# Gate held in the value tile's extra columns, two steps moved from VectorE to GpSimd, and four copies joined into one

### What does this kernel compute?

```python
q, k, v = split_heads(rope(x @ Wq.T)), split_heads(rope(x @ Wk.T)), split_heads(x @ Wv.T)
k_feat, q_feat = elu(k) + 1, elu(q) + 1
memory    = einsum('bhsd,bhse->bhde', k_feat, v)
norm_term = k_feat.sum(axis=2)
mem_out   = einsum('bhsd,bhde->bhse', q_feat, memory) / einsum('bhsd,bhd->bhs', q_feat, norm_term)[..., None]
attn      = softmax(q @ k.T / sqrt(16)) @ v
g         = sigmoid(gate)                       # one number for each head
combined  = g * mem_out + (1 - g) * attn
x = layernorm(x + combined @ Wo.T)
x = layernorm(x + moe(x))                       # 8 experts, top 2, and shared experts
```

### Which lines change?

The columns of ones in V become gate columns: column 16 holds 1 + exp(-gate) and column 17 holds 1 + exp(gate), written once at the start, so that the reciprocal of the product's column already is the gate's share over the sum. The two gate products after the reciprocals go, and with them three small operations on VectorE that made the two shares of the gate. For each group, the four scaled copies out of PSUM become one instruction; the sum with the memory's output goes to GpSimd, and so do the rows of the first layer norm (as a multiplication and an addition), for which VectorE prepares the scale and the shift. The transposes that follow wait for GpSimd's semaphores instead of VectorE's.

```diff
@@ both products with V wait once for the gate columns @@
+                    if b == 0:
+                        pe.wait_ge(gate_columns, 2)
@@ TensorE, "ct" and "xt" @@
-                    after_turn(pe, ("ot", GB * b + GB - 1))
+                    pe.wait_ge(c_sum, GB * (b + 1))
...
-                    pe.wait_ge(normed, b + 1)
+                    pe.wait_ge(normed_attn, b + 1)
@@ ScalarE @@
-                    if name == "mem0" and b == 0:
+                    if name == "gate":
                         act.wait_ge(ld_small, 32)
-                        nc.scalar.activation(gmix[:, 1, :], gmix[:, 0, :], ACT.Exp, scale=-1.0).then_inc(sigm, 1)
+                        for n, sign in enumerate((-1.0, 1.0)):
+                            ins = nc.scalar.activation(gmix[:, 1 + n, :], gmix[:, 0, :], ACT.Exp, scale=sign)
+                        ins.then_inc(gate_exp, 1)
@@ GpSimd @@
+                    if name == "ot":
+                        h0 = (b % GB) * HG
+                        after_turn(pool, ("ot", b))
+                        cv = c_tok[:, :, h0 * D:(h0 + HG) * D]
+                        nc.gpsimd.tensor_tensor(cv, cv, mem_tok[:, b // GB % 2, :, h0 * D:(h0 + HG) * D], ALU.add).then_inc(c_sum, 1)
+                    if name == "ln_apply":
+                        pool.wait_ge(scaled, b + 1)
+                        for t in range(TILES):
+                            row = x_sb[:, b * TILES + t, :]
+                            ins = nc.gpsimd.tensor_scalar(row, row, std[:, 1, t:t + 1], std[:, 2, t:t + 1], ALU.mult, ALU.add)
+                        ins.then_inc(normed_attn, 1)
@@ VectorE, "mem" @@
-                    link(nc.vector.reciprocal(rden[:, 0, :, :], gv[:, :, :, D]))
-                    link(nc.vector.tensor_tensor(rden[:, 1, :, :], rden[:, 0, :, :],
-                                                 gmix[:, 2, :].rearrange("p (c h) -> p c h", c=HC), ALU.mult))
+                    if b >= 2 and n == 0:
+                        dve.wait_ge(c_sum, GB * (b - 1))
+                    link(nc.vector.reciprocal(rden[:, n % 2, :, :], gv[:, :, :, D]))
@@ VectorE, "ot" @@
-                    link(nc.vector.reciprocal(rsum[:, 0, :, :], gv[:, :, :, D]))
-                    link(nc.vector.tensor_tensor(rsum[:, 1, :, :], rsum[:, 0, :, :],
-                                                 gmix[:, 3, h0:h0 + HG].unsqueeze(1).broadcast_to([P, TILES, HG]), ALU.mult))
+                    link(nc.vector.reciprocal(rsum[:, G % 2, :, :], gv[:, :, :, D + 1]))
...
-                    for t in range(TILES):
-                        ins = nc.vector.tensor_tensor(
-                            c_tok[:, t, h0 * D:(h0 + HG) * D].rearrange("p (h d) -> p h d", h=HG),
-                            gv[:, t, :, 0:D], rsum[:, 1, t, :].unsqueeze(2).broadcast_to([P, HG, D]), ALU.mult)
-                    link(ins)
-                    cv = c_tok[:, :, h0 * D:(h0 + HG) * D]
-                    ins = nc.vector.tensor_tensor(cv, cv, mem_tok[:, bb % 2, :, h0 * D:(h0 + HG) * D], ALU.add)
+                    ins = nc.vector.tensor_tensor(c_tok[:, :, h0 * D:(h0 + HG) * D].rearrange("p t (h d) -> p t h d", h=HG),
+                                                  gv[:, :, :, 0:D], rsum[:, G % 2, :, :].unsqueeze(3).broadcast_to([P, TILES, HG, D]), ALU.mult)
@@ VectorE, the gate's columns, once, at the end of the work before the first scores @@
-                        if s == ("mem0", 0):
-                            dve.wait_ge(sigm, 1)
...
+                    if name == "gate":
+                        dve.wait_ge(gate_exp, 1)
+                        dve.wait_ge(init_p, 1)
+                        for n in range(2):
+                            share = gmix[:, 1 + n, :].unsqueeze(1).broadcast_to([P, 2 * TILES, HEADS])
+                            nc.vector.tensor_scalar(v_sb[:, :, :, :, D + n].rearrange("p a t h -> p (a t) h"), share, 1.0, 1e30,
+                                                    ALU.add, ALU.min).then_inc(gate_columns, 1)
@@ VectorE, "ln_apply" @@
-                        normalise(b, b)
+                        dve.wait_ge(std_ready, b + 1)
+                        if b > 0:
+                            dve.wait_ge(normed_attn, b)
+                        link(nc.vector.reciprocal(std[:, 1, :], std[:, 0, :]))
+                        nc.vector.scalar_tensor_tensor(out=std[:, 2, :], in0=mv[:, :, 0], scalar=-1.0, in1=std[:, 1, :],
+                                                       op0=ALU.mult, op1=ALU.mult).then_inc(scaled, 1)
```

More of the change, by code:

```diff
@@ L288, in build_block @@
         ident_sb = sb("ident_sb", [P, P])
-        gmix = sb("gmix", [P, 4, HEADS])
+        gmix = sb("gmix", [P, 3, HEADS])
         eps_sb = sb("eps_sb", [P, 1])
@@ L329, in build_block @@
         mv = sb("mv", [P, TILES, 2])
-        std = sb("std", [P, 2, TILES])
+        std = sb("std", [P, 3, TILES])
         NT = B * TILES
@@ L366, in build_block @@
         mneg_split = sem("mneg_split"); maxed = [sem(f"maxed{r}") for r in range(2)]
-        sigm = sem("sigm"); ones_ready = sem("ones_ready"); init_v = sem("init_v"); init_p = sem("init_p")
+        gate_exp = sem("gate_exp"); gate_columns = sem("gate_columns"); c_sum = sem("c_sum")
+        scaled = sem("scaled"); normed_attn = sem("normed_attn"); ones_ready = sem("ones_ready"); init_v = sem("init_v"); init_p = sem("init_p")
         stats_ready = sem("stats_ready"); std_ready = sem("std_ready"); normed = sem("normed")
@@ L526, in _ @@
                     if m == 0:
-                        after_turn(sp, ("ot", NG - 1))
+                        sp.wait_ge(c_sum, NG)
                         sp.wait_ge(pv_done, NG * TILES)
@@ L534, in _ @@
                 if b > 0 and n % NF == NF - 2:
-                    sp.wait_ge(normed, B + b)
+                    sp.wait_ge(normed, b)
                     sp.dma_start(out[(b - 1) * S:b * S, :].rearrange("(n p) h -> p n h", p=P),
@@ L538, in _ @@
             for n in range((B - 1) * TILES, B * TILES):
-                sp.wait_ge(normed, 2 * B - 1 + n - (B - 1) * TILES + 1)
+                sp.wait_ge(normed, B - 1 + n - (B - 1) * TILES + 1)
                 sp.dma_start(out[n * P:(n + 1) * P, :], x_sb[:, n, :]).then_inc(stored, 16)
@@ L691, in value_product @@
                 if t == 0:
+                    if G == 0:
+                        pe.wait_ge(gate_columns, 2)
                     if G % GB == 0:
@@ L1052, in banked @@
                             mem_tok[:, b % 2, n, c * P:(c + 1) * P].rearrange("p (h d) -> p h d", h=8),
-                            gv[:, c, :, 0:D], rden[:, 1, c, :].unsqueeze(2).broadcast_to([P, 8, D]), ALU.mult)
+                            gv[:, c, :, 0:D], rden[:, n % 2, c, :].unsqueeze(2).broadcast_to([P, 8, D]), ALU.mult)
                 elif kind == "maxt":
@@ L1181, in _ @@
                             dve.wait_ge(ld_late, 16 * 4)
-                        if s == ("mem0", 0):
-                            dve.wait_ge(sigm, 1)
-                            link(nc.vector.tensor_scalar(gmix[:, 2, :], gmix[:, 1, :], 1.0, None, ALU.add))
-                            link(nc.vector.reciprocal(gmix[:, 2, :], gmix[:, 2, :]))
-                            link(nc.vector.tensor_scalar(gmix[:, 3, :], gmix[:, 2, :], -1.0, 1.0, ALU.mult, ALU.add))
                         banked(s)
```

### What did one profiled run look like?

How to read it: one execution, slowest core, us unless ns; L and a number is a source line. 1 busy time by engine, 2 the same in 40 slices (tenths; PEclk the granted TensorE clock), 3 DMA queues, 4 the chain that set the end, 5 groups by cost and what they waited for, 6 DMA issues and landing times.

```text
span 560.1 us, 8503 instructions
## 1 busy us (share of the span) xinstructions
PE 516.2 (92%) x2976; PEld 265.7 (47%) x2976; DVE 393.2 (70%) x798; ACT 307.2 (55%) x537; POOL 190.7 (34%) x182
## 2 busy tenths in 40 slices
PE   5388799889999999997999999989999999999996
PEld 2235244334444434443344245538644854585476
DVE  1689988798998979985997937892375147514743
ACT  0632697568885688864866955650264036403630
POOL 6138642546244472211101022450236024503430
PEclk9779899999999999998998999999999999999999
DMA  5997090701518006184030045230025003400310
GB/s 179 112 120 240 13 103 19 96 4 27 59 30 114 2 3 84 31 107 137 3 129 2 1 143 104 75 86 12 8 88 151 1 20 88 139 1 31 106 43 29
DMA packets 32123, 38.36 MB, mean 68 GB/s; under 512 B 5201, under 2 KB 24625, under 8 KB 32081
## 3 DMA queue, kind: packets, MB, share of 16 engines
q1 hardware_dynamic: 32080, 37.82, 33.5%
HBM read 22.86 MB, written 2.16 MB: 45 GB/s over the span
## 4 chain that ended last, share of the span: by engine, by line
PE 66%; DVE 19%; DMA 6%; issue 3%; SPq 2%; ACT 2%; POOL 1%; ACTq 0%; DVEq 0%
PE bank L682 21%; PE bank L772 13%; DVE mx L1173 7%; PE bank L713 7%; PE bank L697 7%; PE bank L731 6%; PE bank L563 2%; DMA linear<-wgT 2%; DVE rden L1048 2%; SPq L471 2%; PE bank L558 2%; PE bank L645 2%; DMA stack<-work 1%; DMA cw_dram<-feat_q 1%; DVE c_tok L1074 1%
## 5 line engine op out<-in xcount | busy, mean ns | idle before, releaser
L1173 DVE TENSOR_REDUCE mx<-bank 128x1 f32<-128x512 f32 x256 | 162.4, 680 | 28.2 <-PE bank L713 27.9
L841 ACT ACTIVATE probs_w<-bank 128x512 f32<-128x512 f32 x256 | 143.9, 599 | 52.2 <-PE bank L731 51.6
L682 PE MATMUL bank<-xT_sb,work 128*128 128x512 f16 (+1 forms) x672 | 147.0, 379 | 1.2 <-DVE v_sb L1122 1.2
L958 POOL TENSOR_TENSOR stack<-v_sb,stack 128x512 f16<-128x512 f32 (+1 forms) x56 | 68.7, 1233 | 141.5 <-ACT stack L833 141.5
L713 PE MATMUL bank<-stack 96*128 96x512 bf16 x256 | 99.7, 403 | 17.6 <-DMA stack<-work 10.7
L682 PEld LDWEIGHTS bank<-xT_sb,work 128*128 128x128 f16 (+1 forms) x672 | 66.6, 100 | 78.3 <-DVE v_sb L1122 1.7
L731 PE MATMUL bank<-stack 99*128 99x512 bf16 x256 | 97.2, 392 | 6.5 <-ACT probs_w L841 5.8
L817 ACT ACTIVATE v_sb<-bank 128x512 f32<-128x512 f32 (+1 forms) x56 | 33.2, 594 | 93.3 <-PE bank L682 93.2
L772 PE MATMUL bank<-probs_w,stack 128*128 128x256 f16 (+1 forms) x672 | 74.1, 273 | 1.6 <-DVE probs_w L1220 1.6
L772 PEld LDWEIGHTS bank<-probs_w,stack 128*128 128x128 f16 (+1 forms) x672 | 65.4, 97 | 10.6 <-DVE probs_w L1220 2.1
L697 PE MATMUL bank<-probs_w,v_sb 128*32 128x512 f32 x512 | 69.1, 612 | 0.6 <-ACT probs_w L841 0.4
(11 more groups left out here) (131 smaller groups left out, 569.9 us busy)
## 6 DMA issues: line engine op xcount, KB each, us to landing
stack<-work SPq DMA_DIRECT2D x96, 128.0 KB, 5.5
xT_sb<-xT SPq DMA_DIRECT2D x4, 512.0 KB, 7.1
x_sb<-x SPq DMA_DIRECT2D x1, 2048.0 KB, 16.7
mem_tok<-cw_dram SPq DMA_DIRECT2D x8, 256.0 KB, 3.4
v_sb<-cw_dram SPq DMA_DIRECT2D x8, 256.0 KB, 3.3
linear<-wgT SPq DMA_DIRECT2D x1, 1760.0 KB, 12.6
linear<-wuT SPq DMA_DIRECT2D x1, 1760.0 KB, 6.9
linear<-wdT SPq DMA_DIRECT2D x1, 1664.0 KB, 7.3
```

Source lines behind the costliest of these rows:

```text
L682: ins = nc.tensor.matmul(dst[0:R, :], w[:, jw, c, f * P:f * P + R], xpair[b][:, jx, c, :], start=(c == 0 and p == 0), stop=(c == HC - 1 an ...
L841: nc.scalar.activation(probs[:, n % 8, :], banks[score_bank(n)][:, :], ACT.Exp, scale=SCALE)\
L958: nc.gpsimd.tensor_tensor(hid[0:R, n % HRING, 1, :], hfull[n % 2][0:R, :], hid[0:R, n % HRING, 0, :], ALU.subtract).then_inc(hid_low, 1)
L1173: nc.vector.tensor_reduce(mx[:, i % 2, h * TILES + t:h * TILES + t + 1], banks[max_bank(n)][:, :], AX_X, ALU.max)\
```

### What were the times without the change?

| | |
|---|---|
| time, median of 3 runs (lowest, highest) | 559.66 us (558.37, 559.83) |
| profiled execution: its span; its own time | 560.1 us; none is listed beside the span |
| busy share of the span | PE 92%, VectorE 70%, ScalarE 55%, GpSimd 34% |
| 80 to 120 us, busy of 40 us | PE 37.70, VectorE 34.54, ScalarE 27.51, GpSimd 14.41 |
| 120 to 160 us | PE 37.82, VectorE 36.13, ScalarE 32.92, GpSimd 16.28 |
| 200 to 240 us | PE 39.20, VectorE 36.59, ScalarE 34.65, GpSimd 14.47 |
| 400 to 560 us, busy of 160 us | PE 155.84, VectorE 75.97, ScalarE 56.38, GpSimd 49.50 |
| chain that ended last | PE 66%, VectorE 19% (of which line 1173 7%, line 1048 2%, line 1074 1%), DMA 6% |
| one VectorE operation on 128x256 out of PSUM (line 1237) | 412 ns |
| one GpSimd product of a rotation, 128x1024 (line 972) | 2352 ns |

### What happened to the run time?

Faster: a run takes 2.7% less time than it did.

The changed kernel takes 543.82 us (median; 543.22 to 545.92) beside 559.75 us for the kernel before in the same session: a ratio of 0.9728, with a 95% interval from 0.9697 to 0.976, or 15.9 us by the medians. The forecast was 550.7 us, so the direction was right and the gain larger than forecast by about three quarters; the time lies inside the stated range of 541 to 560 us, near its lower end.

A forecast was written before the change was run, and what follows sets the result against it. The prediction took the attention stretch, 40 to 320 us, as the bound, with TensorE about 94% busy and waiting some 13 us for VectorE. Winning two thirds gave 559.7 - 9 = 550.7 us, range 541 to 560.

The forecast's parts named there:

- VectorE loses 39 us of busy time: Attention stretch: gate products, memory sum, 16 row normalisations and joined copies leave VectorE, less 0.6 us new work: 39 us.
- What can be won is the 13 us: Attention stretch, 40 to 320 us: only TensorE's waits for VectorE, about 13 us, can be gained; the rest is hidden.
- two thirds of it: Share of TensorE's 13 us of waits expected as gain, 9 us, since projections and score products keep TensorE full.
- The long mean: Attention stretch on VectorE: a 16-element product noted as stretched, mean 804 ns beside 212 ns, first with 2.0% of chain.
- about 20 us: GpSimd's added work, 16 sums and 16 normalisations of 256 elements, at half of its 1268 ns for 512.
- The way to the other side: Transposes wait for GpSimd inside a 7.2 us rotation; two to three us in most of eight places, 564 us; slower 0.14.

### Why the forecast had the right direction and too small a gain

**The main cause.** In the kernel before, VectorE multiplied the reciprocals of the memory's sums by the gate, 16 times, 128x16 elements, with both operands in SBUF. At ten of these moments GpSimd was inside an operation of its own, seven times a step of a rotation, and VectorE's product was held until that operation ended: 804 ns in the mean where 174 suffice, 2.2 us at the longest, 10.1 us in all, ahead of maxima that TensorE needs. Folding the gate into V's columns removes that product. With the fold alone the kernel gained 11.5 us (548.81 us, ratio 0.9794). With nothing removed, and only that product's operand read from PSUM (it then multiplies the sums instead of their reciprocals), the kernel gained 9.9 us (549.76 us, ratio 0.9823). With such a product, by ones, put back into the changed kernel for each of the 16 memory outputs, 9.3 us of its gain were lost (553.17 us, ratio 0.9895). The cause is shown from both sides, and the price of this product as 7 to 10 us by the last two runs, at an equal clock (below) and by the ratios.

**"VectorE loses 39 us of busy time."** It lost 31.6. The joined copies came out as priced, 424 ns against 412. The normalisation of 16 rows took 7.6 us with it, not 9.1, and the small new operation that prepares its shift cost 2.9 us for four, where 0.6 were allowed for all new work, since it is itself held behind GpSimd (1.28 us at one place beside the 0.15 us reciprocal ahead of it).

**"What can be won is the 13 us" of TensorE's waits for VectorE, and "two thirds of it": the term that was too small.** It gave 9 us; 15.9 were measured. The waits were the right ones, and the forecast reserved too much of them: they fell from 12.9 to 2.3 us, by 10.6, though projections and score products were to keep TensorE full. The rest is a term that the forecast put at nothing, when it took TensorE's work to stay as it was: TensorE's busy time fell by 6.5 us for the same 2976 products, as fewer of them ran at the lower level of its clock (below). With 1.3 us of other idle time these make the 18.4 us between the two profiled executions; of the 15.9 us between the medians the clock makes about 3. (The forecast's busy share of 94% for TensorE in this stretch is 93% by the trace; nothing hangs on it.)

**The long mean was seen but not followed.** The forecast set 804 ns beside 212 ns for the like product and the 2.0% that the first had of the chain, and then treated all of VectorE's time alike. It named the waits, but not what made them; that the change took away the operation that mattered was in that measure luck, as the moves, priced alike, were worth 1.8 us alone. The sum that was missing stood in the trace: 16 x (804 - 174) + 16 x (678 - 424) = 14.1 us of holds, of the gate product and of the sum with the memory's output. With just these holds removed, by operands from PSUM, the kernel gained 12.4 us (547.88 us, ratio 0.9778).

**GpSimd takes "about 20 us" and is "mostly idle".** 21.9 us measured (16 sums of 823 ns, 16 rows of 559 ns). But with only the sum and the first normalisation moved to GpSimd the kernel gained 1.8 us (558.16 us, ratio 0.9967, interval 0.9941 to 0.9994), though VectorE's busy time fell by 13.5 us; with only the joined copies the gain was not clear of noise (559.83 us, ratio 0.9993). Fold, moves and copies, each alone, add up to 11.5 + 1.8 + 0.4 = 13.7 us, beside 15.2 by the ratio, the same within their intervals. Whether the moves are worth more once the held product is gone (the changed kernel is 3.7 us better than the fold alone, by the ratios) is not settled, nor how the 1.8 us divide between sum and normalisation; neither was tried.

**The way to the other side**, transposes that wait for GpSimd inside a rotation, 564 us: it did not come. The trace of the changed kernel lists no wait of TensorE for GpSimd, and the transposes of the sum and of the rows follow without idle time put down to it; with the two moves alone there was one such wait, of 0.5 us. GpSimd's share of the chain that ended last rose from 1% to 4%, most of it two rotations and the step between them from 40 to 61 us, which the change does not touch.

**The clock, which the forecast did not mention.** TensorE's granted clock has two levels here, 2.4 and 1.2 GHz. Worked out from the granted clock of short stretches, and leaving out the first 40 us, the kernel before ran about 14 us at the lower level (0.91 and 0.66 of the full clock from 56 to 64 us, 0.57 and 0.75 from 260 to 270, 0.68 from 295 to 300) and the changed kernel 3.4 (0.75 and 0.91 from 245 to 255). The first of these falls, in the kernel before: two stretches in the usual columns (times of the engines, then the granted clock third from the end), and two score products.

```profile
56.00:60.00 4.00, 1.62 (x7) 0.69 (x5) 3.93 (x9) 0.60 (x1) 3.92 (x3) 0.91 0.00 0
60.00:64.00 4.00, 3.66 (x14) 1.65 (x12) 3.45 (x7) 3.22 (x6) 2.41 (x2) 0.66 0.00 0
```

```profile
58.83 0.38 PE L713 MATMUL bank<-stack 96*128 96x512 bf16 x1 [2.16 <-DVE mx L1173]
...
60.71 0.64 PE L713 MATMUL bank<-stack 96*128 96x512 bf16 x1
```

A gate product that took 1.00 us at 56.56 made a maximum late, TensorE stood idle for 2.16 us, was busy 1.62 of 4 us, and its clock fell; the next score products took 0.64 us instead of 0.38. That is where the busy time went. The mean of the score products fell from 403 to 394 ns (first pass) and from 392 to 383 (second) with the change, 4.8 us over 512 of them, while their medians stayed at 380 to 382: at the lower level, at 608 to 631 ns in the mean, ran 32 of them before and 14 after, and the others take 382 to 383 in both.

Part of the price of a hold may therefore come by way of the clock. That is argued and not shown: all four profiles with the gate product, or one like it, held have a stretch at the lower level between 57 and 66 us (the kernel before, the moves alone, the copies alone, the product put back), and the changed kernel, the fold alone and the product read from PSUM alone have none from 40 to 240 us, but with both operations read from PSUM there is one at 48 us. The clock is not the main cause. At an equal mean clock, 0.980 or 0.981, and over three sessions, runs of the kernel before took 557.63 to 558.68 us, of the changed kernel 544.07 and 545.92, so that about 13 of the 15.9 us are left; with both operations read from PSUM it is 11 of 12.4 (547.17 us twice), with the gate product alone read from PSUM some 7.6 of 9.9 (549.54 and 550.73), and with the product put back 7.0 are lost, not 9.3 (550.58 beside 543.57, both at 0.984).

### What carries over to other kernels?

Look at an operation's shortest length beside its mean and longest: where the mean of a small VectorE operation with both operands in SBUF is several times its shortest, lay GpSimd's timeline under it, and price the excess, not the busy time. If it stands ahead of something that the busiest engine waits for, the excess is worth most of its length (here 12.4 us for 14.1, 11 at an equal clock). Busy time taken from the same engine with the worst hold left in place was worth little (1.8 us for 13.5, though 4.1 of these were holds too). The cheap cures are to remove the operation or, where a value that serves lies there, to let one operand come from PSUM. Look at what a late result does to the clock of the engine that waits for it as well.

### What did the runs show of the hardware that was not expected?

A VectorE instruction of 174 ns ran 2.22 us because a GpSimd instruction was under way, and ended 0.04 us after it. Reading one operand from PSUM took the hold away entirely: 16 of 16 products took between 173 and 175 ns. In the changed kernel, one GpSimd operation of 2.12 us (first line) has both kinds of VectorE instruction beginning inside it, a reciprocal with one SBUF operand and a scaled product with two:

```profile
140.84 2.12 POOL L415 TENSOR_TENSOR linear<-work 128x1024 f32<-128x1024 f32 x1
```

```profile
141.51 0.15 DVE L1216 RECIPROCAL std<-std 128x4 f32<-128x4 f32 x1
141.70 1.28 DVE L1217 SCALAR_TENSOR_TENSOR std<-mv,std 128x4 f32<-128x4 f32 x1
```

The reciprocal is not held; the product on four elements a partition ends at 142.98, when GpSimd's operation has ended at 142.96. This too is as the Trainium skill's "SBUF — State Buffer", section "Who interferes with whom", states it for two inputs.

Two tensor operands in SBUF are not the only case. In the kernel before, one of the three small operations that made the gate's shares has a single tensor operand there and constants for the rest, and was held as well (VectorE, then GpSimd):

```profile
44.90 1.02 DVE L1187 TENSOR_SCALAR gmix<-gmix 128x16 f32<-128x16 f32 x1
```

```profile
44.62 1.27 POOL L397 TENSOR_TENSOR work<-work 128x512 f32<-128x512 f32 x1
```

It ends at 45.92 us, GpSimd's operation at 45.89. The row normalisation, which has one tensor operand and two columns of scalars, shows the same: its first row, begun inside a GpSimd operation of 2.12 us at 150.50, took 1.41 us, the next ones 0.40. So one SBUF operand kept a reciprocal free, but not a TENSOR_SCALAR.
